# A two-part mixture of experts: routing of the second part two tiles sooner, and work reordered around it

**Profiler page.** One profiled execution on the slowest core, in us unless ns is written; L12 is line 12 of the kernel. 1 busy time (PEld: TensorE's weight loads), 2 busy tenths in 40 slices (PEclk: granted clock), 3 DMA queues, 4 the chain that ended last, 5 costly groups with the idle time before them and its releaser, 6 DMA issues.

```text
span 400.7 us, 5994 instructions
## 1 busy us (share of the span) xinstructions
PE 345.8 (86%) x1799; PEld 247.8 (62%) x1799; DVE 250.8 (63%) x625; ACT 205.0 (51%) x512; POOL 192.1 (48%) x205
## 2 busy tenths in 40 slices
PE   7989988899999578898997787566889979999994
PEld 2463244577777435776876567334767857777772
DVE  2457676556567954976756573459548697566661
ACT  1342535867665634746665456335353455665452
POOL 8600003996345567520756711635030355796653
PEclk9999999999999968988999998959699998999999
DMA  6000014030300312361455532710000310000000
GB/s 219 0 2 1 1 22 176 0 119 9 152 26 15 144 33 73 97 84 54 122 129 135 133 82 89 242 38 0 1 2 1 118 41 0 2 0 0 2 26 26
DMA packets 13359, 24.20 MB, mean 60 GB/s; under 512 B 1585, under 2 KB 8497, under 8 KB 13201
## 3 DMA queue, kind: packets, MB, share of 16 engines
q1 hardware_dynamic: 11088, 18.71, 13.5%
q0 software_dynamic: 2240, 5.12, 6.8%
HBM read 16.74 MB, written 7.08 MB: 59 GB/s over the span
## 4 chain that ended last, share of the span: by engine, by line
PE 62%; DVE 16%; ACT 8%; issue 5%; DMA 4%; POOL 3%; POOLq 0%; SPq 0%; DVEq 0%; ACTq 0%
PE ps L579 4%; PE ps L700 3%; PE ps L702 3%; PE ps L701 3%; PE ps L763 3%; PE ps L862 3%; PE ps L552 3%; PE ps L569 3%; PE ps L788 3%; PE ps L873 2%; PE ps L765 2%; PE ps L764 2%; PE ps L711 2%; POOL area_s L1497 2%; PE ps L773 2%
## 5 line engine op out<-in xcount | busy, mean ns | idle before, releaser
L1509 POOL DMA_INDIRECT xg<-x_rows,rows_i x46 | 44.6, 969 | 38.0 <-issue 23.0
L1471 POOL TENSOR_TENSOR hid_lo<-area_s,hid_hi 128x512 fp32r<-128x512 f32 x32 | 41.4, 1294 | 27.6 <-ACT hid_hi L1243 27.6
L2086 DVE TENSOR_TENSOR area_s<-ps,area_s 128x512 f32<-128x512 f32 x32 | 22.1, 691 | 22.0 <-ACT area_s L1236 18.2
L1188 ACT ACTIVATE area_s<-ps 128x256 f32<-128x256 f32 x46 | 17.7, 385 | 34.6 <-PE ps L765 34.2
L1236 ACT ACTIVATE area_s<-ps 128x512 f32<-128x512 f32 x32 | 19.1, 597 | 24.9 <-PE ps L702 24.8
L2025 DVE TENSOR_TENSOR area_s<-ps,area_s 128x256 f32<-128x256 f32 x46 | 19.4, 422 | 18.8 <-ACT area_s L1188 17.3
L763 PE MATMUL ps<-w,x_hi 128*128 x46 | 23.3, 506 | 8.4 <-DVE x_lo L2018 6.0
L700 PE MATMUL ps<-x_hi,w_hi 128*128 128x512 f32 x64 | 28.6, 447 | 1.8 <-DVE area_s L2091 1.8
L1757 DVE TENSOR_REDUCE m<-ps 128x2 f32<-128x512 f32 x24 | 16.6, 690 | 20.1 <-PE ps L552 20.1
L389 PE MATMUL ps<-warm,ones_bf 128*128 128x512 bf16 x83 | 27.1, 472 | 1.5 <-POOL warm L1370 1.5
L579 PE MATMUL ps<-area_c,area_s 128*128 128x96 f32 x192 | 26.4, 280 | 0.0
(11 more groups left out here) (332 smaller groups left out, 934.7 us busy)
## 6 DMA issues: line engine op xcount, KB each, us to landing
w_raw<-experts_in SPq DMA_DIRECT2D x4, 1536.0 KB, 6.7
y_rows<-area_s SPq DMA_DIRECT2D x23, 256.0 KB, 2.3
w_raw<-experts_in SPq DMA_DIRECT2D x1, 1920.0 KB, 9.1
pack<-pack_in SPq DMA_DIRECT2D x1, 1370.5 KB
w_raw<-experts_in SPq DMA_DIRECT2D x1, 1152.0 KB, 5.5
xg<-x_rows,rows_i POOLq DMA_INDIRECT x46, 3.3
x<-x_in SPq DMA_DIRECT2D x2, 256.0 KB, 2.8
x_rows<-xh SPq DMA_DIRECT2D x2, 256.0 KB, 2.3
```

The costliest lines, as they stand in the source:

```text
L1471: g.tensor_tensor(hid_lo[:, u, :], hid3[:, u, :], hid_hi[:, u, :].bitcast(F32), ALU.subtract).then_inc(s["hid_split"], 1)
L1509: g.indirect_dma_start(out=xg[:, j % GATHERS, :], out_offset=None, in_=x_rows[0:PART if j < PART_TILES else TOK], in_offset=bass.IndirectO ...
L2086: v.tensor_tensor(sil3[:, u, :], ps[:, 6 + k % 2, :], sil3[:, u, :], ALU.mult).then_inc(s["scaled"], 1)
```

**Old kernel.**

- median of 3 runs: 400.57 us (400.20 to 401.13)
- the profiled execution's own time: 402.51 us
- its span: 400.7 us
- mean granted TensorE clock: 0.947 of full speed
- busy PE / DVE / ACT / POOL: 345.8 / 250.8 / 205.0 / 192.1 us
- L1509, `xg` gathers on POOL: 46, 44.6 us busy, 969 ns each

**Task.**

```python
t = t + _L2_attn_ref(_ln_t(t), ...)      # ends with its own layer norm, times gamma, plus beta
t = t + _L2_ffn_ref(_ln_t(t), ...)       # 16 experts, hidden width 256, top 2 of 16
t = t + _L3_attn_ref(_ln_t(t), ...)      # q = softmax(xWq), k = elu(xWk) + 1, running sums of k and of k v
t = t + _L3_ffn_ref(_ln_t(t), ...)       # 8 experts, top 2
...
# the mixture, L2_ffn
top_vals, top_idx = jax.lax.top_k(x @ router_w.T, 2)
weights = jax.nn.softmax(top_vals, axis=-1)
y = (jax.nn.silu(x @ wg) * (x @ wu)) @ wd     # for each expert, weighted into the sum
```

**Modification.** In the L2 mixture, the second half's ranks, places and rows (`rank_part`, `find_places`, `rows_part`, `rows_of_slots`) stand one or two tiles earlier; all eight of its places are found by VectorE, in pieces, where ScalarE found four. VectorE's normalisation of the L2 attention's last token tiles stands behind the first half's row numbers, two tiles of it inside the mixture; their standard deviation on ScalarE moves to j = 3, with a table load on either side. GpSimd splits the weights of experts 10 and 11 between gathers instead of before them. The `yg` gathers stand two tiles later (j = 38 to 44), TensorE's filler products number 8 instead of 14. In the L3 attention, combining tiles 5 to 7 stands between masks, and TensorE turns the second half's tokens ahead of the scores and values of tiles 2 and 1.

```diff
@@ -616,8 +616,8 @@
                 pe.wait_ge(s["starts_ready"], DONE["starts_ready"] + hf + 1)
                 pe.wait_ge(s["places_ready"], DONE["places_ready"] + hf + 1)
                 for n in range(NT):
-                    if n == NT - len(BY_SCALAR):
-                        pe.wait_ge(s["places_by_scalar"], DONE["places_by_scalar"] + len(BY_SCALAR) * (hf + 1))
+                    if hf == 0 and n == NT - len(BY_SCALAR):
+                        pe.wait_ge(s["places_by_scalar"], DONE["places_by_scalar"] + len(BY_SCALAR))
                     k, i = PLACE_ORDER[n]
                     m = mm(ps[:, bank, 0:STARTS], places[hf][:, k * 4 + i, :], begun[hf][:, k * 4 + i, :],
                            start=(n == 0), stop=(n == NT - 1))
@@ -739,7 +739,7 @@
             turn_output(NT - 1)
             keep_clock(2, 4)
             project(NT - 1)
-            keep_clock(14, 4)
+            keep_clock(8, 4)
 
             def turn_gathered(g):
                 if g == 0:
@@ -803,17 +803,17 @@
                 if j == 1:
                     keep_clock(2, 1)
                     turn_gathered(2)
-                if j == 4:
+                if j == 6:
                     for u in range(4, NT):
                         turn_tokens(u, 1, u % 4)
-                if j == 6:
+                if j == 7:
                     pe.wait_ge(s["xTu_ready"], NT)
                     for u in range(4, NT):
                         m = route(u, 1)
                     m.then_inc(s["logits"], 1)
-                if j == 11:
+                if j == 10:
                     rank_part(1, 1)
-                if j == 17:
+                if j == 15:
                     rows_part(1, 1)
                 if j >= 2:
                     turn_hidden(j - 2)
@@ -904,28 +904,29 @@
             pe.wait_ge(s["ctx_ready"], DONE["ctx_ready"] + 1)
             causal_scores(0)
             for i in range(NT):
-                if i == 3:
-                    causal_values(i)
-                    turn_half(1, 5, lambda i: q3p[:, i, :], "q3_ready", 2, "q3T")
-                if i + 1 < NT:
-                    causal_scores(i + 1)
+                if i == 1:
+                    pe.wait_ge(s["q3T_ready"], 1)
+                    turn_half(1, 5, tokens, "x2h_ready", DONE["x2h_ready"] + NT, "xh_T")
+                    causal_scores(2)
+                    pe.wait_ge(s["xT_ready"], 4)
+                    project_in(1, 3, 1, "k3_mm")
+                    project_in(1, 2, 0, "q3_mm")
+                    project_in(1, 4, 2, "v3_mm")
                 if i == 2:
-                    causal_values(i)
+                    causal_scores(3)
                     pe.wait_ge(s["q3_exp_in"], DONE["q3_exp_in"] + 2)
                     running_keys(1, 2)
                     turn_half(1, 3, lambda i: k3[:, i, :], "k3_ready", 2, "k3T")
                     context(1, 4)
+                if i == 3:
+                    causal_values(i)
+                    turn_half(1, 5, lambda i: q3p[:, i, :], "q3_ready", 2, "q3T")
+                if i + 1 < NT and i not in (1, 2):
+                    causal_scores(i + 1)
                 if i == 6:
                     turn_half(0, 4, tokens, "xh_ready", 3, "xh_T")
-                if i not in (2, 3):
+                if i != 3:
                     causal_values(i, {6: lambda: route3(0, 5), 7: lambda: project_out(1, 1)}.get(i))
-                if i == 1:
-                    pe.wait_ge(s["q3T_ready"], 1)
-                    turn_half(1, 5, tokens, "x2h_ready", DONE["x2h_ready"] + NT, "xh_T")
-                    pe.wait_ge(s["xT_ready"], 4)
-                    project_in(1, 3, 1, "k3_mm")
-                    project_in(1, 2, 0, "q3_mm")
-                    project_in(1, 4, 2, "v3_mm")
                 if i == 4:
                     project_out(0, 3)
 
@@ -1169,8 +1170,6 @@
                 if p == 3 * NT - 1:
                     scalar_places(0)
             one_over_std(NT - 1, "z_var", "z_std")
-            act.wait_ge(s["t1_var"], NT)
-            over_sqrt(rstd[:, BY_POOL:NT], zstd[:, BY_POOL:NT, 0], mv[:, BY_POOL:NT, 1]).then_inc(s["t1_std"], NT - BY_POOL)
             nc.scalar.preload_act_table_set("silu_and_others")
 
             def high_gathered(g):
@@ -1205,11 +1204,17 @@
                 swish2(j)
                 if j < 2:
                     high_gathered(j + 1)
-                if j == 4:
+                if j == 6:
                     act.wait_ge(s["xu_T"], NT)
                     a(xT[:, half(1)], ps[:, 1, :], ACT.Copy).then_inc(s["xTu_ready"], 4)
-                if j in (2, 3, 5, 7):
-                    high_weights(12 + (2, 3, 5, 7).index(j))
+                if j == 3:
+                    nc.scalar.preload_act_table_set("natural_log_exp_and_others")
+                    act.wait_ge(s["t1_var"], NT)
+                    over_sqrt(rstd[:, BY_POOL:NT], zstd[:, BY_POOL:NT, 0], mv[:, BY_POOL:NT, 1])\
+                        .then_inc(s["t1_std"], NT - BY_POOL)
+                    nc.scalar.preload_act_table_set("silu_and_others")
+                if j in (1, 2, 5, 7):
+                    high_weights(12 + (1, 2, 5, 7).index(j))
                 if j == 9:
                     tanh_gap(1)
                 if j % 2 and j >= 3:
@@ -1218,8 +1223,6 @@
                     results_out((j - 6) // 2)
                 if j % 2 == 0 and 2 <= j < TILES - 2:
                     high_gathered(TURN_OF[j + 2])
-                if j == 14:
-                    scalar_places(1)
             results_out(ROUNDS - 3)
             nc.scalar.preload_act_table_set("natural_log_exp_and_others")
             act.wait_ge(s["t2_var"], DONE["t2_var"] + 4)
@@ -1448,14 +1451,13 @@
             for u in range(1, 4):
                 normalise_result(u)
                 normalise_tokens(u)
-            pool.wait_ge(w2_in[2], 16)
-            pool.wait_ge(s["av"], 3 * NT // 2)
-            both_weights(8)
+                if u == 2:
+                    pool.wait_ge(w2_in[2], 16)
+                    pool.wait_ge(s["av"], 3 * NT // 2)
+                    both_weights(8)
+            both_weights(9)
             normalise_result(4)
-            both_weights(9)
             normalise_tokens(4)
-            both_weights(10)
-            both_weights(11)
 
             def low_x(n):
 
@@ -1509,11 +1511,13 @@
                 g.indirect_dma_start(out=xg[:, j % GATHERS, :], out_offset=None, in_=x_rows[0:PART if j < PART_TILES else TOK],
                                      in_offset=bass.IndirectOffsetOnAxis(ap=rows_i[:, j:j + 1], axis=0))\
                     .then_inc(xg_in[TURN_OF[j] % 5], 16)
-                if j == 36:
+                if j in (7, 9):
+                    both_weights(10 + (j - 7) // 2)
+                if j == 38:
                     for k in range(4):
                         pool.wait_ge(y_stored[k], 16 + 16 * (FIRST_ROUNDS // 4))
-                if j in (36, 38, 40, 42):
-                    gather_results((j - 36) // 2)
+                if j in (38, 40, 42, 44):
+                    gather_results((j - 38) // 2)
             pool.wait_ge(s["y_mm"], DONE["y_mm"] + ROUNDS)
             g.memset(vexp3[:, :, :], 0.0).then_inc(s["vexp_zero"], 1)
             for k in range(4):
@@ -1941,12 +1945,14 @@
                 v.tensor_copy(place[:, :, t4], place_i[:, :, t4, 0]).then_inc(s["place_known"], 1)
                 dve.wait_ge(s["place_known"], DONE["place_known"] + hf + 1)
 
-            def find_places(hf):
-                for k, i in PLACE_ORDER[0:NT - len(BY_SCALAR)]:
+            def find_places(hf, numbers):
+                for n in numbers:
+                    k, i = PLACE_ORDER[n]
                     t = 4 * hf + i
                     m = v.tensor_scalar(places[hf][:, k * 4 + i, :], count, place[:, k, t:t + 1],
                                         row[:, t:t + 1], ALU.is_equal, ALU.mult)
-                m.then_inc(s["places_ready"], 1)
+                if numbers[-1] in (NT - len(BY_SCALAR) - 1, NT - 1):
+                    m.then_inc(s["places_ready"], 1)
 
             def rows_of_slots(hf, bank):
                 dve.wait_ge(s["rows_mm"], DONE["rows_mm"] + hf + 1)
@@ -1996,14 +2002,12 @@
                     slots_begin(5)
                 if p == 3 * NT - 1:
                     slots_end(0)
-                    find_places(0)
-                    normalise_result(BY_POOL)
+                    find_places(0, range(NT - len(BY_SCALAR)))
             rows_of_slots(0, 5)
             residual2(NT - 1)
             spread2(NT - 1)
-            normalise_result(BY_POOL + 1)
             experts_of_tiles(0)
-            normalise_result(NT - 1)
+            normalise_result(BY_POOL)
 
             def low_weights(e):
                 dve.wait_ge(s["w2_high"], DONE["w2_high"] + e - 11)
@@ -2048,16 +2052,19 @@
                 add_first(t)
                 add_second(t)
 
```

(45 more changed lines are left out.)

**Estimate beforehand.** The prediction took the kernel to be bound, where the change acts, by chains across engines, mostly GpSimd's row gathers. Mixture 5.4 us plus L3 attention 2 us gave 7.4 us gained, hence 393.0 us, range 387.5 to 397.5.

**Outcome.** The kernel now needs 1.1% less time.

The changed kernel took 396.57 us (median of four runs, 395.98 to 397.27) against 400.85 us before (four runs, 400.20 to 402.68). The ratio is 0.9887, 95% interval 0.9848 to 0.9926, so 4.5 us less by the ratio. It is faster, and inside the predicted range of 387.5 to 397.5, but 3.6 us above the predicted 393.0. The profiled execution took 395.98 us, and 402.51 before: both profiles lie at the outer ends of their kernels' times, so the two traces differ by more than the kernels do.

A forecast was written before the change was run, and what follows sets the result against it.

The forecast's parts named there:

- The gathers: L2 mixture, GpSimd: gathers restart near 185.5, stored results ready near 210.5, last tile turned near 231.6 instead of 237: 5.4 us gained.
- The start: Start of the L2 mixture: up to 3 us gained as the table load skips the last normalisation, lost again by tile 4.
- VectorE's split of expert 12: Early L2 mixture: it must await GpSimd's split of expert 11 behind ten gathers, about 159.6 us; before, 160.07.
- VectorE nearly full up to the last places, TensorE only 1 us ahead: L2 mixture after expert 12's split: about 21 us of VectorE work, products of places near 183 instead of 186.24 us.
- the feared way to a slower kernel: Mixture tiles 3 to 14: denser VectorE and ScalarE hold up TensorE, costing 5 us, ending about 402; slower given 0.05.
- The attention: L3 attention: filling VectorE's gaps between masks brings normalised tokens about 3.4 us earlier, 1.7 to 2 us net.
- The sum: Whole kernel: 5.4 us from the mixture's gathers plus 2 from the L3 attention, 7.4 us gained.

**Why the prediction was right in direction and too large.**

The 4.5 us have two main causes, about half each by the traces. First, the L3 attention: VectorE combines and normalises the last token tiles in gaps between score masks, so they are ready 4 us sooner, and TensorE turns them ahead of the values of tile 1. With this order alone the kernel was 2.3 us faster (ratio 0.9942, interval 0.9902 to 0.9982), and with only this order undone the changed kernel lost 3.4 us. Second, the end of the mixture: GpSimd issues one gather every 1.26 us in order, and the gathers of results, which must wait for stored results, now stand behind two more tiles. 14 gathers instead of 16 follow the wait up to the last tile, 2.5 us; with only this undone the ratio went back to 0.9996. By itself on the kernel before it measured 0.9973, with an interval that holds 1, so what it is worth without the rest stays open. The sooner routing, which gives the change its name, is no cause: with the ranks, places and rows put back the kernel measured 0.9816 instead of 0.9887.

- The gathers. Said: the second half's gathers restart near 185.5 us, the stored results are ready near 210.5, the last tile is issued at 228.2 and turned near 231.6. Measured: 185.51, 210.12, 227.79 and 232.27. These times were right. What was wrong is the credit: the early restart bought nothing, since GpSimd idled again later, 3.66 us for free buffers and 2.19 at the wait for stored results, and with the rows product two tiles later the gathers started at 185.66 just the same.
- The start. Said: up to 3 us gained, because the table load no longer waits for the last normalisation, and lost again by tile 4. From the first gather to the product of tile 0 it is indeed 3.08 us less (4.70 instead of 7.78), but the load by itself explains only 1.0 of that. The other 2.06 need TensorE's filler products to be 8 instead of 14, which the prediction does not name: before, the filler held up the turn of tile 0 until 147.67, after its rows had landed (an estimate from the traces, no run separates the two). And 8.4 us were gained at tile 0 in all, since the first gather came 5.4 us sooner: 4.3 because VectorE operations no longer last until one of GpSimd's weight splits ends (1.81, 1.29, 0.73 and 1.20 us before, 0.23, 0.17, 0.17 and 0.19 after), 0.56 is there before the change acts, and some 0.5 is the moved normalisation. The lead at tile 4 was still 7.7 us. VectorE's split of expert 12 ran at 154.57, not 159.6: it does follow the split behind ten gathers, but these started 5.4 us sooner.
- VectorE nearly full up to the last places, TensorE only 1 us ahead. The outcome was met, 1.1 us at tile 20, but by luck: neither the lead of 8.4 us nor the waits that spent it again were foreseen. From tile 4 to tile 20 TensorE waited 9.3 us for VectorE instead of 4.1, and was busy for 32.9 us instead of 30.5 with the same work, at a mean granted clock of 0.87 instead of 0.90. In the changed kernel the rank product waits 2.05 us for VectorE and the clock is at 0.50 in the two microseconds from 170; with the routing a tile or two later the wait is 0.66 us, the clock stays at 1.00 there, and tile 20 comes 3.2 us sooner. So the feared way to a slower kernel (denser VectorE holds TensorE up, and its clock falls in the gaps) named a real cost; what it missed is that the start would pay for it.
- The attention. Said: tokens 3.4 us earlier, 1.7 to 2 us net. Measured: 4.1 us earlier, 2.4 us net in the traces. Right, slightly small.
- The sum. Said: 5.4 + 2 = 7.4 us. The traces give 4.6 + 2.4 = 7.0 us at the end of the attention and 6.6 of span, the ratio 4.5. The mis-sized term is the mixture's: it was read from one execution of the kernel before, 402.51 us against a median of 400.57, in which TensorE was at 1.2 GHz for part of tiles 0 and 1 (a mean granted clock of 0.66 from 149 to 153 us, 1.00 in another trace of the same code). The kernel with only the attention's order changed runs the same code up to the mixture's end, and had the first gather of results at 209.47 instead of 211.81 us and the L3 attention's first turn at 243.60 instead of 245.90. Measured from that trace the mixture gains 2.3 us instead of 4.6, and the changed kernel reaches its own first gather of results 0.65 us later than it: nothing of the early start is left there, and the gain comes behind it, from the two gathers fewer. 2.3 + 2.4 = 4.7 us is close to the 4.5 of the timed runs. How much of the 2.3 us between the two traces of the same code is the clock is not shown; 0.9 are there at the first gather already.

Where the page "SBUF — State Buffer" of the Trainium skill (section "Who interferes with whom") says that a VectorE instruction with two inputs in SBUF and a GpSimd instruction that reads SBUF exclude each other, the second waiting until the first is done, the rows agree: an operation that takes 0.23 us took 1.81 and ended 0.07 us after the split that had started 0.08 us ahead of it.

What stays open: the intervals of the parts are about 0.4% wide to either side (routing put back 0.8%), as much as some parts are worth. The 2.8 us that the sooner routing costs are not told from less by the times alone. With the splits of experts 10 and 11 put back ahead of the gathers the ratio was 0.9914, interval 0.9864 to 0.9964, so whether the changed kernel would lose nothing without its early start, or up to some 3 us, is not settled. The filler of 8 instead of 14 products was not run by itself.

**What to carry to other kernels.**

When an in-order queue holds both the operands of the next stage and work that waits for an earlier one, count how many entries stand behind that wait up to the last operand: each costs its issue time, here 1.26 us, and routing sooner does not shorten it. Moving work to an earlier step pays only if the engine that does it has room there; otherwise the consumer waits, and here its clock was at times lower behind the wait. When several gates lie ahead of one step, find the one that opens last before crediting a gain: a table load, a filler and a gather stood ahead of tile 0. Before taking a gain from one trace off a median, see how far the traced execution lies from the median, and compare the same code in another trace.

**What the runs showed of the hardware that was not expected.**

- VectorE operations of 128x8 and 128x16 elements took 1.29 and 1.20 us instead of 0.17 and 0.19 us when a 128x768 split ran on GpSimd (1.82 us), and ended within 0.1 us of it. Operations of 128x128 elements took 1.63 and 1.86 us beside GpSimd's cast and split, 0.34 and 0.35 without. With the two splits of experts 10 and 11 put back ahead of the gathers, the two small ones were stretched again, to 1.28 and 1.21 us, and one between them to 0.73.
- Two table loads on ScalarE with two small activations between them took 152.40 - 149.19 = 3.21 us in all, 1.28 us for each load, and the next operation started 0.02 us after the second. "ScalarE: Activation LUTs" of the Trainium skill (section "What ACT_TABLE_LOAD costs") gives about 1.28 us and a drain of 1.38 us beside it; the load agrees, no drain is seen in this timeline, and the measurement decides.
- The same code at the same place ran at different clocks in three executions: from 149 to 153 us, tiles 0 and 1 of the mixture, the mean granted clock was 0.66 in the kernel before, 0.63 in the kernel in which only the later gathers of results differ, and 1.00 in the kernel in which only the later attention differs. In all three it had been at 0.50 from 142 to 145 us. TensorE had waited 1.86 us for the first operand of tile 0 in the first, 1.87 in the second and 2.27 in the third, so the length of the wait alone does not tell it.
